# Two-block MetaFormer on 8 cores: bulk loads on ScalarE's queue, four small-tap buffers, and a ring of neighbours moved in groups of 31 blocks

## The chip, the cores and the metric

The kernel runs on 8 cores of one Trainium2 chip. The same program runs on all of them; only the order of the batches in a core's inputs differs. The time is that of the slowest core, in microseconds (us) on the device. Each core has TensorE (PE; PEld is its weight load), VectorE (DVE), ScalarE (ACT), GpSimd (POOL) and SyncE (SP). DMAs are issued from SP's queue (q1 in the profile) and from ScalarE's queue (q10), and both feed the core's 16 DMA engines. SPq and ACTq are the issuing sequencers.

## What is computed

The input is x of shape (16, 96, 56, 56) in float32. Four stages follow one another: a depthwise convolution block, a feed-forward block with binarized weights and group-wise quantization, a window attention block, and a mixture of four experts of which two are kept. The change lies in the first:

```python
def _dw_conv_bn(x, w, gamma, beta):
    y = conv_general_dilated(x, w, ..., feature_group_count=C)
    mean = jnp.mean(y, axis=(0, 2, 3), keepdims=True)
    var = jnp.var(y, axis=(0, 2, 3), keepdims=True)
    ...
out = _dw_conv_bn(x, w_large, ...)         # 31 x 31 taps, 96 channels
out = out + _dw_conv_bn(x, w_small, ...)   # 5 x 5 taps
x = x + _L0_conv_ref(_ln_c(x), ...)
```

The statistics of the batch norm run over all 16 images, so every core convolves all 16 images of all 96 channels.

## The kernel before

`norm_statistics` (0 to about 112 us) streams x once for the channel norm. `convolve` (about 112 to 890 us) does both convolutions. `ffn_first`, `ffn_second`, `attention` and `moe` follow, and no line of their own work is touched by the change.

In `convolve` an image is cut into tiles of 8 rows by 16 columns, so a tile's 128 pixels are the partitions, and a channel's 7 x 4 tiles of 16 images are the free dimension. A block is one tile of all 16 images: 16 float16 numbers, 32 bytes. Blocks of one column of tiles stand in a row of 7 plus one blank (`BLOCK_ROW` = 8), and a group of 5 such rows (`GROUP` = 40 blocks) holds one channel's high or low float16 half. A pair of channels has four groups.

The work goes in 48 pairs of channels. For each channel TensorE does 45 matmuls of the 31 x 31 kernel (15 block shifts, three products each; `p_large`, L538 to L540), and then 6 of the 5 x 5 kernel (`p_small`, the same three lines): three on `tile_x` and three on `ring_x`. The second operand of the latter holds, on 112 partitions, the pixels of the ring of width 2 around each tile, which belong to neighbouring tiles. It is filled by DMAs from SBUF to SBUF (`shifted`, L437 to L445): six DMAs for the edges (`edges_moved`; four of 16 partitions with a run of 5344 bytes each, two of 16 partitions with 4832 bytes), and, when these six have landed, four for the corners (`corners_moved`; 4 partitions, 4832 bytes). A run covers all four groups and the blanks between them. `ring_x` has three places (`RING`), so the edges of pair n wait until TensorE has finished pair n-3 (`conv_done`, L451).

SP issues, in program order and for each pair: small taps (five DMAs, L148, two places, `SMALL_RING` = 2, so they wait for `conv_done` of the pair two before), corners (four, L442, behind a wait for the edges to land, L462), one load of a pair of x (`x_c`, 448 KB, L158), edges (six, L442), and now and then others: own images (`x1`, 672 KB for 8 channels, L480), biases (L1320), and at channel 20 the whole set of 15 DMAs of the experts' weights (L1823 to L1829). Whatever waits on SP holds up all that is behind it. ScalarE's queue issues the large taps, two DMAs of 480 KB for each channel (L132, three places), and ScalarE copies results out of PSUM. The first matmul of `p_small` of a pair (L538, `p_small<-tile_x`) waits for the small taps and for all ten moves of the pair.

`staggered` (L14) sets the order: a stage with lag L handles channel s-L at step s.

## Time and profile before

| | us |
|---|---|
| median of 3 runs | 1685.42 (1681.77 to 1690.01) |
| the profiled execution, slowest core | 1684.87 |
| its span, core 2 | 1683.1 |
| spans of the 8 cores | 1659.2 to 1683.1 |

The profile shows one execution on core 2. Busy times of the engines are shares of the span; the granted clock is that of TensorE. The convolution takes some 46% of the span. TensorE's clock over the whole span was 0.939 to 0.949 of full speed on the 8 cores. The rows that matter stand below; a row of a timeline gives its start, its duration, the engine, line and operation, and in brackets how long the engine had been idle before and what ended that.

### The profile page before, as it was taken

What the parts mean: (1) busy time and instruction counts of PE and PEld (TensorE: products, weight loads), DVE (VectorE), ACT (ScalarE), POOL (GpSimd) and SP (SyncE); (2) the same over time, 40 slices, a digit from 0 to 9 for tenths busy, and PEclk for the clock granted to TensorE, in tenths of its full rate; (3) what the DMA queues carried; (4) which work ended last, traced back from release to release, by engine and by line L of the source; (5) the groups of instructions that cost most, each with busy time, mean ns of one, the idle gap of its engine ahead of it and who ended that gap; (6) DMA issues with size and microseconds to landing.
All of it is one profiled execution on the core that took longest, in us unless ns stands there. A gap on an engine that the chain in (4) does not pass through costs nothing. (4 is left out here: it accounts for less than half of the span.)

```text
span 1683.1 us, 33594 instructions; the slowest of 8 cores (1659.2 to 1683.1 us)
## 1 busy us (share of the span) xinstructions
PE 1467.5 (87%) x12114; PEld 983.1 (58%) x12114; DVE 1246.7 (74%) x2647; ACT 1046.5 (62%) x1643; POOL 463.3 (28%) x612
## 2 busy tenths in 40 slices
PE   5857989799899899899986879977989886799998
PEld 2325667576666577667664535535666664466665
DVE  6865667577676577667646988978999995488888
ACT  3534555455555465555544648956888885688886
POOL 5000221212222122212226831102555554111110
PEclk9988999899999999999997989987999997599999
DMA  9998999999999999999960000000000000011212
GB/s 249 249 218 193 206 225 224 211 214 224 208 222 202 215 229 232 213 226 229 210 134 1 1 1 1 1 1 2 3 3 3 3 2 2 16 55 55 55 55 59
DMA packets 77958, 204.01 MB, mean 121 GB/s; under 512 B 17204, under 2 KB 36344, under 8 KB 77618
## 3 DMA queue, kind: packets, MB, share of 16 engines
q1 hardware_dynamic: 49756, 106.37, 26.6%
q10 hardware_dynamic: 28038, 95.50, 25.6%
q8 instruction: 98, 1.61, 0.4%
q14 instruction: 66, 0.54, 0.1%
HBM read 169.38 MB, written 4.89 MB: 104 GB/s over the span
## 5 line engine op out<-in xcount | busy, mean ns | idle before, releaser
L538 PE MATMUL p_large<-tile_x,p_matrices 128*128 128x240 f16 (+5 forms) x1440 | 430.6, 299 | 13.5 <-DVE p_matrices L684 13.5
L539 PE MATMUL p_large<-tile_x,p_matrices 128*128 128x240 f16 (+5 forms) x1440 | 430.4, 299 | 0.0
L540 PE MATMUL p_large<-tile_x,p_matrices 128*128 128x240 f16 (+5 forms) x1440 | 429.4, 298 | 0.0
L511 POOL TENSOR_TENSOR x<-x,p_small_part 128x336 f32<-128x336 f32 x47 | 43.1, 917 | 582.8 <-ACT p_small_part L648 582.8
L599 ACT ACTIVATE p_matrices<-taps 128x1920 f16<-128x1920 f16 x96 | 172.4, 1796 | 28.5 <-issue 28.5
L538 PEld LDWEIGHTS p_large<-tile_x,p_matrices 128*128 128x128 f16 x1440 | 147.0, 102 | 69.0 <-ACT p_matrices L599 14.2
L692 DVE BATCH_NORM_STATS2 p_part<-p_y 128x6 f32<-128x448 f32 x96 | 60.2, 627 | 170.6 <-PE p_means L578 89.1
L539 PEld LDWEIGHTS p_large<-tile_x,p_matrices 128*128 128x128 f16 x1440 | 142.3, 99 | 55.0 <-issue 3.9
L540 PEld LDWEIGHTS p_large<-tile_x,p_matrices 128*128 128x128 f16 x1440 | 142.4, 99 | 51.7 <-issue 5.0
L1790 POOL TENSOR_TENSOR a_p_lo<-a_p_f,a_p_hi 128x384 f16<-128x384 f32 x128 | 114.3, 914 | 120.3 <-ACT a_p_f L1641 119.6
L621 ACT ACTIVATE p_y<-p_large 128x336 f32<-128x336 f32 x96 | 42.4, 442 | 148.1 <-PE p_large L540 148.1
L684 DVE COPY p_matrices<-taps 128x1920 f16<-128x1920 f16 x96 | 109.4, 1140 | 0.0
L2201 DVE TENSOR_TENSOR m_h_lo<-m_h,m_h_hi 128x1176 f16<-128x1176 f32 x64 | 87.4, 1372 | 21.5 <-ACT m_h_hi L2107 20.5
L2099 ACT ACTIVATE m_h<-m_y 128x1176 f32<-128x1176 f32 x64 | 73.6, 1150 | 42.0 <-PE m_y L2039 38.7
L621 ACT ACTIVATE p_y_small<-p_small 128x336 f32<-128x336 f32 x96 | 44.1, 459 | 80.2 <-PE p_small L540 80.2
L538 PE MATMUL p_small<-tile_x,small_taps 128*128 128x448 f16 x96 | 34.7, 362 | 62.8 <-issue 54.1
L648 ACT ACTIVATE p_small_part<-p_y_small,p_offset,p_gain 128x168 f32<-128x168 f32 x96 | 45.4, 520 | 68.1 <-DVE p_offset L752 68.0
L672 DVE TENSOR_TENSOR tile_x<-p_norm,tile_x 128x896 f16<-128x896 f32 x48 | 52.4, 1092 | 47.4 <-ACT tile_x L587 47.4
L694 DVE BATCH_NORM_STATS2 p_part<-p_y_small 128x6 f32<-128x448 f32 x96 | 60.0, 625 | 29.0 <-ACT p_y_small L622 28.8
L274 PE MATMUL p_total<-p_x_in,ident 128*128 128x448 f32 x136 | 61.1, 594 | 21.1 <-DMA p_x_in<-in_x_tile 21.0
L2107 ACT ACTIVATE m_h_hi<-m_h 128x1176 f16<-128x1176 f32 x64 | 75.1, 1182 | 1.0
L2037 PE MATMUL m_y<-m_t_hi,w_hi 98*128 98x392 f16 x192 | 65.7, 342 | 9.3 <-ACT m_h L2099 9.3
(354 smaller groups left out, 4019.0 us busy)
## 6 DMA issues: line engine op xcount, KB each, us to landing
taps<-lines ACTq DMA_DIRECT2D x186, 480.0 KB, 9.0
x_c<-in_x_tile SPq DMA_DIRECT2D x48, 448.0 KB, 9.0
p_ring_x<-tile_x SPq DMA_DIRECT2D x192, 83.5 KB
m_gates<-gates SPq DMA_DIRECT2D x16, 588.0 KB, 4.9
p_x_in<-in_x_tile SPq DMA_DIRECT2D x20, 448.0 KB, 8.3
x<-in_x_own SPq DMA_DIRECT2D x12, 672.0 KB, 10.4
p_ring_x<-tile_x SPq DMA_DIRECT2D x96, 75.5 KB
p_x_in<-in_x_tile SPq DMA_DIRECT2D x20, 336.0 KB, 9.8
```

Source lines behind the costliest of these rows:

```text
L274: mm = pe.matmul(total[:, 0:COLS], ident[:], x_in[:, n % XRING, c], start=(n + c == 0), stop=False)
L538: pe.matmul(out, t_hi, hi, start=first, stop=False)
L539: pe.matmul(out, t_hi, lo, start=False, stop=False)
L540: return pe.matmul(out, t_lo, hi, start=False, stop=last)
L599: act.activation(spread_to(c, 0), every_shift(c, 0), ACT.Copy).then_inc(hi_spread, 1)
L621: act.activation(image_first(to, WHOLE), by_image(source, WHOLE), ACT.Copy).then_inc(done, 1)
L684: dve.tensor_copy(spread_to(c, 1), every_shift(c, 1)).then_inc(lo_spread, 1)
L1790: pool.tensor_tensor(p_lo[:, u, bank].rearrange("p h q -> p (h q)"), p_f[:, u, bank], p_hi[:, u, bank].rearrange("p h q -> p (h q)"), ALU. ...
L2037: pe.matmul(o, w1_hi[:, cols], t_hi[0:BIASED, g % KEPT, :], start=True, stop=False)
L2099: act.activation(h[:, u], y1[:, :, 0:TILE], ACT.Gelu, scale=1.0 / W_SCALE).then_inc(active[u], 1)
L2107: act.activation(h_hi[:, n % KEPT], h[:, u], ACT.Copy).then_inc(hi_made[u], 1)
L2201: dve.tensor_tensor(h_lo[:, n % KEPT], h[:, u], h_hi[:, n % KEPT], ALU.subtract).then_inc(lo_made[u], 1)
```

## The change

Seven edits, all around `convolve`:

1. `shifted` moves only the 31 blocks of each group that hold data (`GROUP_BLOCKS`), in four runs of 992 bytes for each partition, and the edges' four longer moves are cut to the same form. GpSimd sets the blanks of `ring_x` to zero once, at the start, and SP waits for that (`ring_cleared`).
2. The loads of x pairs move from SP to ScalarE's queue, right behind `halves`.
3. The loads of own images move from SP to ScalarE's queue, in 24 pieces of 4 channels, issued earlier.
4. Small taps have four places. They are loaded one pair earlier, and wait for the pair four before.
5. Corners come at lag `MOVE`, which leaves them between the edges of their pair and those of the next one.
6. The experts' 15 DMAs are issued in five parts of three, at channels 17 to 25.
7. The scaling of the experts' weights on VectorE starts at channel 36, not 32.

```diff
-RING_BLOCKS = 3 * GROUP + (CBLOCKS - 1) * BLOCK_ROW + RBLOCKS
-RING_RUN = (RING_BLOCKS + 2 * BLOCK_ROW) * B
+GROUP_BLOCKS = (CBLOCKS - 1) * BLOCK_ROW + RBLOCKS
+RING_RUN = (4 * GROUP + BLOCK_ROW) * B
-SMALL_RING = 2
+SMALL_RING = 4
+SMALL_FIRST = 2
-X1_CHUNK = 8
+X1_CHUNK = 4
...
-        PREPARE, MOVE, SPREAD, CONVOLVE, MOMENTS, VARIANCE, FINISH = 0, 1, 3, 4, 5, 6, 7
-        EXPERTS_LOADED, EXPERTS_HALVED = 20, 32
+        PREPARE, MOVE, X1_LOADED, SPREAD, CONVOLVE, MOMENTS, VARIANCE, FINISH = 0, 1, 2, 3, 4, 5, 6, 7
+        EXPERTS_LOADED, EXPERTS_HALVED = (17, 19, 21, 23, 25), 36
...
-        def shifted(eng, n, to, source, first, count, step, from_block, to_block, length):
+        def shifted(eng, n, to, source, first, count, step, from_block):
...
-            eng.dma_start(bass.AP(ring_x[:].tensor, ring_x[:].offset + to[0] * per_to + n % RING * RING_RUN + to_block * B,
-                                  [[to[1] * per_to, count], [1, length * B]]),
+            eng.dma_start(bass.AP(ring_x[:].tensor, ring_x[:].offset + to[0] * per_to + n % RING * RING_RUN + BLOCK_ROW * B,
+                                  [[to[1] * per_to, count], [GROUP * B, 4], [1, GROUP_BLOCKS * B]]),
                           bass.AP(source[:].tensor, source[:].offset + first * per + at + from_block * B,
-                                  [[step * per, count], [1, length * B]])).then_inc(x_moved[n % RING], 16)
+                                  [[step * per, count], [GROUP * B, 4], [1, GROUP_BLOCKS * B]])).then_inc(x_moved[n % RING], 16)
...
             def load_next_small_taps(n):
-                if n + SMALL_RING < PAIRS:
-                    sp.wait_ge(conv_done, 2 * n + 2)
-                    load_small_taps(sp, small_lines, channel_buffers, n + SMALL_RING)
+                if n >= SMALL_FIRST:
+                    before(sp, conv_done, 2 * (n - SMALL_RING) + 2)
+                    load_small_taps(sp, small_lines, channel_buffers, n)
...
-            staggered(C, [(end_of_pair(lambda n: corners_moved(sp, n)), MOVE + 1), (first_of_pair(load_next), MOVE), (first_of_pair(lambda n: edges_moved(sp, n)), MOVE), (load_rest, MOMENTS),
-                          (end_of_pair(load_next_small_taps), MOMENTS)])
+            sp.wait_ge(ring_cleared, 2)
+            staggered(C, [(first_of_pair(load_next_small_taps), PREPARE), (end_of_pair(lambda n: corners_moved(sp, n)), MOVE),
+                          (first_of_pair(lambda n: edges_moved(sp, n)), MOVE), (load_rest, MOMENTS)])
...
+            pool.memset(ring_x[:, :, 0:BLOCK_ROW * B], 0.0).then_inc(ring_cleared, 1)
+            between = ring_x[:, :, (GROUP - 1) * B:]
+            pool.memset(bass.AP(between.tensor, between.offset, [list(between.ap[0]), [RING_RUN, RING], [GROUP * B, 4], [1, (BLOCK_ROW + 1) * B]]),
+                        0.0).then_inc(ring_cleared, 1)
...
+            staggered(C, [(first_of_pair(halves), PREPARE), (first_of_pair(load_next), PREPARE), (spread_high, SPREAD), (end_of_pair(finish), FINISH),
+                          (copy_large, CONVOLVE), (copy_small, CONVOLVE), (load_next_taps, SPREAD), (load_x1, X1_LOADED),
+                          (end_of_pair(deviation), VARIANCE)])
```

On SP, in the steady part of `convolve`, a round of the kernel before reads as follows (from the corners of one pair to the corners of the next; `small_taps1` is the second of two places):

```order
L442 DMA p2_ring_x<-p2_ring_x 4x2416 x4
L158 DMA x_c<-in_x_tile 128x896
L442 DMA p2_ring_x<-tile_x 16x2672 x4
L442 DMA p2_ring_x<-tile_x 16x2416 x2
L148 DMA small_taps1<-small_lines 128x1x512
L148 DMA small_taps1<-small_lines 40x1x512 x2
L148 DMA small_taps1<-small_lines 16x1x512 x2
L442 DMA p2_ring_x<-p2_ring_x 4x2416 x4
```

The same round of the changed kernel:

```order
L443 DMA p2_ring_x<-p2_ring_x 4x4x496 x4
L443 DMA p2_ring_x<-tile_x 16x4x496 x6
L149 DMA small_taps3<-small_lines 128x1x512
L149 DMA small_taps3<-small_lines 40x1x512 x2
L149 DMA small_taps3<-small_lines 16x1x512 x2
L443 DMA p2_ring_x<-p2_ring_x 4x4x496 x4
```

The x pair has left the round, the moves have four runs for each partition, and the small taps between edges and corners are those of the pair after.

On ScalarE, from one pair's `p_small` copies to the next channel's spread (`tile_x<-p_norm` makes the high halves of a pair, `p_matrices` spreads large taps), the kernel before has:

```order
L622 ACTIVATE p_y_small<-p_small,p_in_tile 128x112
L132 DMA taps<-lines 128x1x1920 x2
L638 ACTIVATE p_dev<-p_wvar,p_eps 128x4
L587 ACTIVATE tile_x<-p_norm 128x2x4x112
L599 ACTIVATE p_matrices<-taps 128x1920
```

and the changed kernel has:

```order
L631 ACTIVATE p_y_small<-p_small,p_in_tile 128x112
L133 DMA taps<-lines 128x1x1920 x2
L647 ACTIVATE p_dev<-p_wvar,p_eps 128x4
L584 ACTIVATE tile_x<-p_norm 128x2x4x112
L159 DMA x_c<-in_x_tile 128x896
L608 ACTIVATE p_matrices<-taps 128x1920
```

One issue of 448 KB now stands ahead of every second spread of large taps; an issue of `x<-in_x_own 128x672` stands behind the taps of every fourth channel.

## Rows read from the trace of the kernel before

**Rows 1.** The page: span, and DMA busy share in 40 slices.

```profile
span 1683.1 us, 33594 instructions; the slowest of 8 cores (1659.2 to 1683.1 us)
...
DMA  9998999999999999999960000000000000011212
```

**Rows 2.** Busy time by stretch: PE, PEld, DVE, ACT, POOL; granted clock, DMA share, GB/s.

```profile
140.00:880.00 740.00, 685.90 (x4871) 490.31 (x4868) 491.54 (x1076) 397.88 (x649) 170.79 (x271) 0.97 0.96 215
```

**Rows 3.** Timeline of PE: first matmul of the 5 x 5 kernel, five pairs.

```profile
135.21 0.54 PE L538 MATMUL p_small<-tile_x,small_taps 128*128 128x448 f16 x1 [8.74 <-DMA p_ring_x<-p_ring_x]
...
330.30 0.54 PE L538 MATMUL p_small<-tile_x,small_taps 128*128 128x448 f16 x1 [8.82 <-issue]
...
618.01 0.35 PE L538 MATMUL p_small<-tile_x,small_taps 128*128 128x448 f16 x1
...
632.25 0.35 PE L538 MATMUL p_small<-tile_x,small_taps 128*128 128x448 f16 x1
...
880.41 0.35 PE L538 MATMUL p_small<-tile_x,small_taps 128*128 128x448 f16 x1
```

**Rows 4.** Waits of PE in 120 to 840 us: us in total, times, longest.

```profile
PE p_small L538 <- issue: 49.8, 17, 8.8
```

**Rows 5.** Waits of SP's sequencer, whole span: us in total, times, longest.

```profile
SPq L442 <- DMA p_ring_x<-tile_x: 184.1, 46, 9.6
...
SPq L148 <- PE p_small L540: 2.4, 4, 0.9
```

**Rows 6.** Timeline of SP, one round of one pair.

```profile
512.89 2.54 SPq L442 DMA_DIRECT2D p_ring_x<-p_ring_x  x4
515.48 0.44 SPq L158 DMA_DIRECT2D x_c<-in_x_tile  x1
516.03 5.03 SPq L442 DMA_DIRECT2D p_ring_x<-tile_x  x6
521.10 3.97 SPq L148 DMA_DIRECT2D small_taps<-small_lines  x5
529.53 2.54 SPq L442 DMA_DIRECT2D p_ring_x<-p_ring_x  x4
```

**Rows 7.** Instructions of the tile ring_x: min/median/max ns, first and last start.

```profile
L442 SPq DMA_DIRECT2D p_ring_x<-p_ring_x x192: 584/603/1204, 130.7 to 866.6; - x192
```

**Rows 8.** DMA queues in 140 to 880 us: packets, MB, share of 16 engines.

```profile
q10 hardware_dynamic: 26480, 90.39, 55.6%
q1 hardware_dynamic: 35100, 67.57, 39.7%
```

**Rows 9.** The same, 599 to 602 us (mostly ring moves, q1 alone).

```profile
q1 hardware_dynamic: 168, 0.49, 100.0%
```

**Rows 10.** The same, 605 to 609 us, then q1 in 618 to 623 us (mostly small taps).

```profile
q10 hardware_dynamic: 256, 0.87, 81.0%
q1 hardware_dynamic: 236, 0.22, 23.3%
...
q1 hardware_dynamic: 147, 0.17, 16.7%
```

**Rows 11.** Issue durations in ns, min/median/max: 64 partitions with one run, with four.

```profile
L213 SPq DMA_DIRECT2D p_x_in<-in_x_tile x20: 465/466/2987, 18.5 to 89.9; - x20
...
L215 SPq DMA_DIRECT2D p_x_in<-in_x_tile x20: 585/599/3164, 19.1 to 90.5; - x20
```

**Rows 12.** Timeline of SP: first issue of the experts' weights, and what follows them.

```profile
305.27 0.58 SPq L1824 DMA_DIRECT2D m_first<-in_ew  x1
...
318.91 3.61 SPq L148 DMA_DIRECT2D small_taps<-small_lines  x5
```

**Rows 13.** ScalarE's longest wait in 120 to 840 us, and large taps to landing.

```profile
ACT p_y L621 <- PE p_large L540: 137.1, 46, 4.5
...
DMA to landing us min/median/max: 5.0/9.2/17.1
```

**Rows 14.** GpSimd's memset of 8112 float16 on 128 partitions, ns.

```profile
L266 POOL MEMSET tile_x<- x1: 6855/6855/6855, 16.4 to 16.4; 128x8112 f16 x1
```

More of the change, by code:

```diff
@@ L223, in _ @@
                 load_taps(sp, lines, channel_buffers, c)
-            for n in range(1, SMALL_RING):
+            for n in range(1, SMALL_FIRST):
                 load_small_taps(sp, small_lines, channel_buffers, n)
@@ L465, in corners_moved @@
                 for to, first, right in ((side * SIDE, edge + (TC - EDGE) * EDGE, 1), (edge + TC * EDGE, edge, -1)):
[L466 removed]
+                    shifted(eng, n, (to, 1), ring_x, first, EDGE * EDGE, 1, BLOCK_ROW + BLOCK_ROW * right)
         @block.sync
         def _(sp):
[L470 to L474 removed]
             def load_rest(c):
[L478 to L482 removed]
+                if c in EXPERTS_LOADED:
+                    experts.load(sp, EXPERTS_LOADED.index(c))
                 if c in BIASES_PLACED:
@@ L589, in halves, with load_next, load_x1 @@
                     high_of(0)
+            def load_next(n):
+                if n + PLACES < PAIRS:
+                    act.wait_ge(centred, n + 1)
+                    load_pair(act, x_tile, channel_buffers, n + PLACES)
+            def load_x1(c):
+                if c % X1_CHUNK == 0:
+                    n = c // X1_CHUNK
+                    act.dma_start(x1[:, n * X1_CHUNK:(n + 1) * X1_CHUNK, :], x_own[n]).then_inc(x1_loaded[n % 2], 16)
             def spread_high(c):
@@ L1820, in moe_weights, with load @@
         sem(f"m0_{n}") for n in ("loaded", "scaled", "halved", "step", "drawn"))
-    def load(sp):
-        for e in range(EXPERTS):
+    def load(sp, e):
+        if e < EXPERTS:
             sp.dma_start(first[0:C, e * HID:(e + 1) * HID], w1[e]).then_inc(loaded, 16)
```

25 lines of the change are left out of this document (7 added, 18 removed).

## The prediction

> **What bounds the kernel now.** I read the page's slices first [rows 1]: the DMA engines are busy nine tenths or more up to about 880 us, through the channel norm and the whole convolution, and hardly at all after it. The change touches only the convolution, so I look there. In 140 to 880 us TensorE is busy 685.9 of 740 us, and the DMA engines 96% [rows 2]. Two resources near their limit do not yet say which one sets the pace, so the next view is TensorE's timeline, cut to the first 5 x 5 matmul of each pair [rows 3]. Where TensorE does not wait, two such matmuls are 632.25 - 618.01 = 14.24 us apart. Over all 47 steps they take 880.41 - 135.21 = 745.2 us, or 15.86 each; 47 x 14.24 would be 669.3. So 75.9 us are lost against a TensorE that never waits, and all of it at this one instruction: 17 waits of 49.8 us in 120 to 840 us [rows 4], besides the first one of 8.74 us [rows 3]. The rest of the 75.9 us is the pace after a wait: the matmul after an idle of 8.8 us lasts 0.54 us, not 0.35 [rows 3]. TensorE never waits for the large taps.
>
> That matmul needs small taps and the ten ring moves, all issued by SP. SP waited for TensorE 4 times, 2.4 us in all, but 46 times, 184.1 us, for its own edges to land before it could issue the corners [rows 5]. So SP is never ahead. One round of it [rows 6]: corners 2.54 us, the x pair 0.44, edges 5.03, small taps 3.97, then a wait from 525.07 to 529.53; 16.6 us in all. From the first corners at 130.7 to the last at 866.6 [rows 7], 47 rounds take 735.9 us, 15.66 each. **The pace is SP's round of 15.66 us, against 14.24 us of TensorE**, and the longest part of that round is the time to land of the edges, which depends on how much else the 16 DMA engines have.
>
> **The change part by part.** The sum is a new round of SP, at 47 rounds.
>
> *The x pair leaves SP's round.* 0.44 us and the gaps around it, 516.03 - 515.48 = 0.55 us [rows 6]. It also no longer stands ahead of the edges in q1. The bytes remain, in q10. I take -0.55 us; at the other end 0, if the landing alone sets the round.
>
> *Fewer bytes of ring, in more packets.* Before, a pair moves 64 runs of 5344 bytes and 48 of 4832, 574 KB in 112 runs. After, 112 x 4 runs of 992 bytes, 444 KB in 448 runs. What a byte costs on q1: in 140 to 880 us, 39.7% of 16 engines for 740 us is 4700 engine-us for 67.57 MB, 14.4 bytes per ns and engine [rows 8]. In a stretch of mostly ring moves it is 48 engine-us for 0.49 MB, 10.2 bytes per ns [rows 9]. In stretches of mostly small taps, whose runs are 1024 bytes and thus nearest to the new ones, 0.22 MB take 14.9 engine-us (14.8 bytes per ns) and 0.17 MB take 13.4 (12.7) [rows 10]. Now: 574 / 14.4 / 16 = 2.49 us of every engine per pair, or 3.52 by the price of rows 9. After: 444 / 14.8 / 16 = 1.88 to 444 / 12.7 / 16 = 2.19. The saving lies between 2.49 - 2.19 = 0.30 and 3.52 - 1.88 = 1.64 us. If the new runs cost what rows 9 show, it is 2.49 - 2.72 = -0.23, a loss. I take 0.65 us: most of the time the moves run beside large taps, at the price of rows 8, and only some of it at that of rows 9.
>
> *Ten issues with four runs each.* An issue for 64 partitions with one run takes 466 ns, with four runs 599 ns [rows 11]. Ten such issues stand in the round: at most +1.3 us. The moves have a fourth of those partitions, so I take +0.5; the low end is 0.
>
> *Small taps one pair earlier, four places.* The same five issues. Their wait for TensorE is gone, but it was 2.4 us in all [rows 5], so this buys no time of the round; it lets SP run further ahead once its round is shorter than 14.24 us. Corners at lag `MOVE` keep their neighbours on SP (edges, small taps, corners), so this alone costs and saves nothing; what would be late is the corners behind five more issues, 3.97 us, which stood there before too.
>
> *The experts in five parts.* Before, SP spends 318.91 - 305.27 = 13.6 us on 15 issues between edges and small taps [rows 12], and the next pair begins with a wait of 8.82 us [rows 3]. After, three issues, about 2 us, in each of five rounds, between corners and edges. The wait of 8.82 us goes; some of the 10 us comes back in small pieces. I take -5 us once.
>
> *ScalarE's new issues.* 46 of x and 24 of own images. ScalarE waits 137.1 us for `p_large` alone [rows 13] and is busy 397.9 of 740 us [rows 2], so about 0.45 us more in every 14.24 is covered. If the cover were gone, it would be 46 x 0.45 = 21 us. Large taps land 9.2 us after their issue, at most 17.1 [rows 13], and three places leave them about three channels, 21 us. With 448 KB more in their queue they land later, by one x pair at 215 GB/s [rows 2], 2 us.
>
> *GpSimd's clearing.* 2112 numbers per partition at 6855 / 8112 = 0.85 ns are 1.8 us [rows 14]. It starts at the head of the stage, and SP's first edges must in any case wait for the first pair to be normalized; 0, at most +2 us. The first corners land earlier, since the x pair ahead of them is gone; I take -2 us from the first wait of 8.74 us. VectorE's shifted scaling has one answer: nothing.
>
> *The sum.* The round changes by -0.55 - 0.65 + 0.5 = -0.7 us, to 14.96, still above 14.24: 47 x 0.7 = 32.9 us. With 5 and 2 it is 39.9 us, all on the path, since every later stage starts after this one. The profiled execution took 1684.87 us, its span 1683.1; the median is 1685.42, half a microsecond off. **1684.9 - 39.9 = 1645.0 us.**
>
> **Does the ring's finer cut lose turns?** In the 4 us of rows 10, q10 had 256 packets and q1 236, completion writes among them, though q10 moved four times the bytes: the queues seem to take turns by packet. The Trainium skill, "DMA: Bandwidth & Descriptors", section "Queues, rings and completion order", says that an engine goes round the queues that have work, one packet of descriptors at a time. The counts above agree with it; by the rule the ring's 448 packets need 448 turns where 112 did before, which would make the third rival below, 1706 us, the outcome rather than 1645.
>
> **The rivals.**
>
> *TensorE becomes the bound.* If the saving on bytes is near its upper end (-1.64), the round is 15.66 - 0.55 - 1.64 + 0.5 = 13.97 us, below 14.24. Then the 75.9 us go, and some 3 us of the first wait: 1606 us. For it: rows 9, and that small taps now lie a pair ahead. Against: DMA engines at 96% have to move the other 2776 KB per pair as before.
>
> *Nothing comes of it.* Edges still land when q10 lets them, and the four-run issues cost the whole 1.3 us: -0.55 - 0.3 + 1.3 = +0.45, less 7 us once, and anything between that and -0.2 per round; 1676 to 1694, say 1684 us.
>
> *Lost turns: slower.* In q1 each engine now has 28 ring runs per pair, not 7, and the small taps' 15 beside them. Each turn can cost a q10 packet first: 55.6% of 16 engines x 740 us over 26480 packets is 249 ns [rows 8]. The edges alone, 24 runs per engine at 249 + 75 ns, would take 7.8 us to land when q10 always has work; the x pair's 8 and the edges' 6 take 14 turns before, 14 x 249 plus 0.448 MB and 0.486 MB at 14.4 bytes per ns (4.1 us), 7.5 us. That is even. But a corner move goes from 4 runs to 16, and stands behind small taps that wait for turns too. The point from which this decides is a round longer than 15.66 + 7/47 = 15.8 us: +0.6 per round is 47 x 0.6 - 7 = +21 us, 1706 us.
>
> *The loads starve the large taps.* If x pairs and own images in q10 push large taps beyond their 21 us, ScalarE and VectorE wait at `p_matrices` and half of the gain returns: 1665 us. Against it: at most 17.1 us so far [rows 13].
>
> **How the numbers follow.** The sum as worked out, 1628 to 1660: 0.42. TensorE as the bound, 1606: 0.17. Starved taps, 1665: 0.10. Nothing, 1684: 0.15. Lost turns, 1706: 0.16. The likeliest is 1645. To hold 0.8 the range starts at 1603, under the second case, and ends at 1694, so it leaves out the last case. A measurement of this kernel can tell 0.5%, 8.4 us, from no change. Faster than 1677 are the first three cases, 0.69, less 0.01 for their tails; within 1677 to 1694 lies the fourth, 0.15; slower is the last with that tail, 0.17.
>
> **What would show it.** Right: SP's round near 15 us, the edges' wait under 184 us by some 30, DMA share still above 0.93, waits at the 5 x 5 matmul left but shorter, no 8.8 us one near pair 12, no x or ring wait elsewhere. TensorE as the bound: steps of 14.24 us throughout, and SP waiting for `conv_done`. Lost turns: edges that land later than now, q1's share per MB above 69.6 engine-us. Starved taps: waits at `p_matrices` for `taps`. The prediction fails above all if the price of a 992-byte run between SBUF partitions is not near that of the 1024-byte loads from memory, since no row shows such runs.

## The result and the profile after

| | before | after |
|---|---|---|
| median, us | 1684.12 | 1678.96 |
| the profiled execution | 1684.87 | 1675.6 |
| its span, slowest core | 1683.1 | 1673.8 |
| spans of the 8 cores | 1659.2 to 1683.1 | 1645.8 to 1673.8 |

Twenty runs of each, side by side, give a ratio of 0.996 [0.9941, 0.9979], or about -7 us. Forecast were -40 us. The gain is there, but under the 0.5% that was named as the bound of a change that counts. The medians are over all runs, some of them in a slower state in which the cores of one die show a lower clock, and the ratios are of fast runs alone.

The page of after, its span and the DMA share in 40 slices, which answer to [rows 1]:

```profile
span 1673.8 us, 33608 instructions; the slowest of 8 cores (1645.8 to 1673.8 us)
...
DMA  9998999989999989899940000000000000011111
```

Where all slices of the convolution but one read 9 before, several now read 8. The same stretch as in [rows 2], with the same columns:

```profile
140.00:880.00 740.00, 692.43 (x4928) 496.00 (x4927) 499.47 (x1091) 400.21 (x656) 175.01 (x277) 0.97 0.93 205
```

The DMA share has fallen from 0.96 to 0.93, and TensorE is busy 6.5 us more. Much of that fall is not in the steady part. The loads now end earlier, and in 820 to 880 us of before and then of after the share is:

```profile
820.00:880.00 60.00, 55.70 (x399) 39.85 (x397) 34.45 (x85) 31.04 (x50) 14.07 (x24) 0.97 0.77 170
```

```profile
820.00:880.00 60.00, 60.00 (x445) 44.07 (x443) 37.24 (x97) 33.03 (x57) 16.73 (x27) 1.00 0.58 138
```

TensorE's timeline, the same first matmul of the 5 x 5 kernel as in [rows 3] (start, duration, idle before it and what ended that):

```profile
135.31 0.54 PE L535 MATMUL p_small<-tile_x,small_taps 128*128 128x448 f16 x1 [7.45 <-DMA p_ring_x<-p_ring_x]
...
311.07 0.53 PE L535 MATMUL p_small<-tile_x,small_taps 128*128 128x448 f16 x1 [7.62 <-issue]
...
676.70 0.54 PE L535 MATMUL p_small<-tile_x,small_taps 128*128 128x448 f16 x1 [6.80 <-issue]
...
872.76 0.35 PE L535 MATMUL p_small<-tile_x,small_taps 128*128 128x448 f16 x1
```

47 steps take 872.76 - 135.31 = 737.45 us, 15.69 each, against 15.86. So the waits are fewer and nearly as long. The waits of TensorE in 120 to 840 us, which answer to [rows 4] (total, times, longest):

```profile
PE p_small L535 <- issue: 47.4, 11, 8.2
```

And those of SP for the edges, which answer to [rows 5]:

```profile
SPq L443 <- DMA p_ring_x<-tile_x: 197.5, 42, 8.8
```

This is the row that speaks against the forecast: 197.5 us, not "under 184 us by some 30". SP waits longer for the edges than before. Rounds of SP now (start, duration, issues), which answer to [rows 6]:

```profile
641.23 2.78 SPq L443 DMA_DIRECT2D p_ring_x<-p_ring_x  x4
644.12 4.52 SPq L443 DMA_DIRECT2D p_ring_x<-tile_x  x6
648.68 3.63 SPq L149 DMA_DIRECT2D small_taps<-small_lines  x5
660.29 2.77 SPq L443 DMA_DIRECT2D p_ring_x<-p_ring_x  x4
663.18 3.89 SPq L443 DMA_DIRECT2D p_ring_x<-tile_x  x6
```

The first of these rounds has an idle stretch of 660.29 - (648.68 + 3.63) = 7.98 us in which SP waits for edges; the one in [rows 6] had 529.53 - (521.10 + 3.97) = 4.46 us. And the corners issued at 660.29 let TensorE go on at 676.70 only [the timeline of TensorE above], 676.70 - (660.29 + 2.77) = 13.6 us after the last of them was issued.

The slowest core is one of eight, and another one in each profile. The timelines of all eight, of the same matmul and of the corners on SP, give means that are steadier. In the table: the step of TensorE from pair to pair (47 of them), its idle time at that matmul (us in all, the first wait left out), and SP's round from corners to corners. These are worked out from the timelines of one profiled execution each; they will serve to read the runs.

| kernel | median us | ratio [95%] | step | idle | SP's round |
|---|---|---|---|---|---|
| before | 1684.12 | 1 | 15.77 | 50.2 | 15.61 |
| after | 1678.96 | 0.996 [0.9941, 0.9979] | 15.45 | 38.4 | 15.29 |
| e1 | 1702.66 | 1.0104 [1.0061, 1.0148] | 16.02 | 57.3 | 15.86 |
| e2 | 1661.98 | 0.9889 [0.9850, 0.9927] | 15.18 | 29.1 | 15.05 |
| e3 | 1630.77 | 0.9690 [0.9655, 0.9726] | 14.54 | 8.2 | |
| e4 | 1696.86 | 1.0083 [1.0055, 1.0110] | 15.98 | 56.7 | |
| e5 | 1680.65 | 0.9931 [0.9900, 0.9963] | 15.28 | 32.1 | 15.10 |
| e6 | 1669.56 | 0.9909 [0.9879, 0.9939] | 15.41 | 34.6 | 15.23 |
| e7 | 1679.52 | 0.9968 [0.9939, 0.9998] | 15.51 | 40.0 | 15.38 |
| e8 | 1660.36 | 0.9864 [0.9826, 0.9903] | 15.15 | 28.1 | 14.97 |
| e9 | 1705.15 | 1.0142 [1.0110, 1.0174] | 16.22 | 61.9 | |
| e10 | 1671.81 | 0.9961 [0.9925, 0.9996] | 15.57 | 37.9 | |
| e11 | 1664.71 | 0.9881 [0.9841, 0.9921] | 15.27 | 26.9 | |
| e12 | 1663.90 | 0.9900 [0.9865, 0.9935] | 15.36 | 31.4 | |
| e13 | 1641.28 | 0.9740 [0.9708, 0.9772] | 14.83 | 18.4 | 14.67 |
| e14 | 1635.38 | 0.9721 [0.9704, 0.9737] | 14.77 | 16.2 | 14.54 |
| e15 | 1649.15 | 0.9812 [0.9798, 0.9826] | 14.92 | 20.9 | 14.75 |
| e16 | 1646.18 | 0.9799 [0.9780, 0.9818] | 15.01 | 13.2 | |
| e17 | 1639.48 | 0.9760 [0.9739, 0.9782] | 14.78 | 13.4 | 14.58 |
| e18 | 1641.26 | 0.9748 [0.9706, 0.9791] | 14.73 | 15.1 | 14.47 |

Each ratio is against the kernel before on the same chip (medians there of 1679 to 1684 us). The median of a few runs moves more than the ratio does, so the ratios decide.

A second table takes the round of SP apart. The traces hold every write to the semaphore of a pair's ring moves, so they show when its edges and its corners have landed, and every DMA packet with its time. "Issuing" runs from SP's first corner issue to the end of its last edge issue, "edges" from there to the landing of the last edge, "late" from there to the next corner issue; the three make up the round. "Corners" runs from the last corner issue to the landing of the last corner. "Work" is the time of all DMA packets of a pair, divided by 16 engines, and the share is work over step. All are means of the eight cores in us, over pairs 4 to 46 (work: 4 to 45); the last pairs, which run faster, are left out, so the rounds are 0.1 to 0.3 us longer than in the first table.

| kernel | issuing | edges | late | round | corners | work | share |
|---|---|---|---|---|---|---|---|
| before | 7.59 | 8.00 | 0.22 | 15.82 | 6.06 | 15.27 | 0.963 |
| after | 7.49 | 8.02 | 0.10 | 15.61 | 7.19 | 14.95 | 0.961 |
| e1 | 7.06 | 9.09 | 0.04 | 16.19 | 8.72 | 15.56 | 0.961 |
| e2 | 7.85 | 7.21 | 0.21 | 15.28 | 5.79 | 14.72 | 0.966 |
| e5 | 8.19 | 7.03 | 0.05 | 15.26 | 5.33 | 14.82 | 0.968 |
| e6 | 8.24 | 7.11 | 0.05 | 15.39 | 5.37 | 14.74 | 0.961 |
| e7 | 7.31 | 8.16 | 0.17 | 15.63 | 7.28 | 15.06 | 0.964 |
| e8 | 7.71 | 7.25 | 0.23 | 15.19 | 5.36 | 14.70 | 0.967 |
| e13 | 7.74 | 6.89 | 0.20 | 14.83 | 4.79 | 14.45 | 0.974 |
| e14 | 6.68 | 7.71 | 0.44 | 14.82 | 5.39 | 14.72 | 0.996 |
| e15 | 6.14 | 8.76 | 0.14 | 15.05 | 7.33 | 14.75 | 0.985 |
| e17 | 5.86 | 7.66 | 1.19 | 14.71 | 7.11 | 14.53 | 0.989 |
| e18 | 6.81 | 7.79 | 0.08 | 14.68 | 5.49 | 14.54 | 0.989 |

Three things are to be read here. SP issues the corners within 0.3 us of the last edge's landing in 94% to 96% of the rounds of before, after and e2, so its round is issuing plus landing, as the forecast had it. TensorE's waits hang on that: all 127 waits at the first 5 x 5 matmul of before on the eight cores (the first pair left out), and all 93 of after, end within 0.3 us of the landing of the pair's last ring move, so it is never the small taps that come last. And the DMA engines' work alone is 14.5 to 15.6 us for a pair, in every kernel more than TensorE's 14.24.

### The profile page after: what moved, and what is told of

Its sections match the earlier page's. It is cut to its first block and busy times, and to the rows that moved or that the text cites. A ratio compares the mean times of both kernels' runs of the same rounds, so it can differ in the third digit from the quotient of the medians.

```text
span 1673.8 us, 33608 instructions; the slowest of 8 cores (1645.8 to 1673.8 us)
## 1 busy us (share of the span) xinstructions
PE 1463.6 (87%) x12114; PEld 980.6 (59%) x12114; DVE 1250.8 (75%) x2647; ACT 1046.7 (63%) x1643; POOL 465.2 (28%) x614
## 3 DMA queue, kind: packets, MB, share of 16 engines
q1 hardware_dynamic: 57532, 70.79, 18.4%
```

## The experiments

Two theories run through them. **W**: the pace is SP's chain, one round of issues plus the wait for the edges, as the forecast had it. **H**: some of the 16 DMA engines are the bound, those that carry a DMA of few partitions (the corners are moves of 4), and a wait of SP or TensorE is only where that shows. A third, **E** in the forecasts, is that the work summed over all 16 engines is the bound. Beside them stands the question which of the seven edits gains and which gives back.

### Which edit gained, which gave it back

**e1** is after with the old long runs (and without the clearing); **e2** is before with the finer cut and the clearing alone. The core of the edit, in the one direction or the other:

```diff
-                                  [[to[1] * per_to, count], [GROUP * B, 4], [1, GROUP_BLOCKS * B]]),
+                                  [[to[1] * per_to, count], [1, length * B]]),
```

> The changed kernel with the ring moved as before: runs of 5344 and 4832 bytes that cover the blanks, no clearing by GpSimd; loads on ScalarE's queue, four small-tap buffers and the experts in parts stay. Theory A (turns): the finer cut saves 0.44 us of DMA work per engine and pair, but gives it back as landing time, since 448 packets take turns with ScalarE's queue; then this kernel is as fast as the changed one or faster, ratio to the kernel before 0.990 to 0.996, and corners land within about 8 us. Theory B (bytes): the finer cut carried the gain; then the ratio is 0.998 to 1.005 and SP's round is back at 15.6 us.

> The kernel before with the finer cut of the ring alone: four runs of 992 bytes for each partition and the blanks set once. Theory A (turns): ratio to the kernel before 1.000 to 1.010, SP's round 15.6 us or longer, corners up to 12 us in landing. Theory B (bytes): ratio 0.985 to 0.993, SP's round about 15.2 us.

Measured: e1 1.0104, about 17 us slower than before; e2 0.9889, about 19 us faster. Of e1 and then of e2, SP's wait for the edges:

```profile
SPq L443 <- DMA p_ring_x<-tile_x: 257.0, 46, 13.1
```

```profile
SPq L442 <- DMA p_ring_x<-tile_x: 144.2, 44, 9.7
```

Against 184.1 us before [rows 5]. So the finer cut is a gain, of 1.1% alone and of 1.0104 - 0.996 = 1.4% beside the other edits, and the other edits together cost 0.7% to 1.0%. The forecast gave those a gain of 0.55 us per round. Theory B (bytes) holds for both; e1 is slower than even its upper end of 1.005.

**e3** is after without the corners from the fourth pair on (the output lacks them); **e4** is after with the corners taken straight from `tile_x` in eight moves of 2 partitions, so that nothing waits for the edges.

```diff
-            eng.wait_ge(x_moved[n % RING], MOVES * 16 * (n // RING) + EDGES * 16)
...
+                    for col in range(EDGE):
+                        shifted(eng, n, (to + EDGE * col, 1), tile_x, (col_at + col) * TR + row_at, EDGE, 1,
+                                LEAD + down + BLOCK_ROW * right)
```

> The changed kernel without the four corner moves from the fourth pair on, so the outermost 4 x 4 ring pixels of later pairs are those of an earlier pair and the 5 x 5 convolution is computed from wrong corners. SP then never waits for its own edges. If the chain edges, wait, corners sets the pace, TensorE becomes the bound: steps of 14.24 us, ratio 0.955 to 0.965. If the work of the DMA engines sets it, only the corners' share goes (0.3 us of 15.3 per pair): ratio 0.985 to 0.99.

> The changed kernel with the corners taken straight from the tile, by eight moves of two partitions instead of four of four partitions out of the ring; they need no wait for the edges. All of the ring's data moves as before, and SP issues four DMAs more per pair (2.6 us). If SP's wait for its own edges sets the pace, SP's round falls to its issues (about 12 us), TensorE becomes the bound, and the ratio is 0.955 to 0.97. If the work of the DMA engines sets it, the ratio stays at 0.99 to 1.00 and TensorE still waits at the first 5 x 5 matmul, with SP well ahead.

Measured: e3 0.969, between the two forecasts; e4 1.0083, above both. In e3 the packets of a pair take 14.78 us of every engine (share 1.02 of a step of 14.53), so there the DMA engines are full and their own work is what is left. In e4 SP no longer waits for edges, 14 issues in one go:

```profile
502.34 3.61 SPq L149 DMA_DIRECT2D small_taps<-small_lines  x5
506.00 9.75 SPq L443 DMA_DIRECT2D p_ring_x<-tile_x  x14
515.79 3.61 SPq L149 DMA_DIRECT2D small_taps<-small_lines  x5
```

and still TensorE waits 59.8 us, of e4:

```profile
PE p_small L535 <- issue: 59.8, 14, 7.9
```

But e4 is no clean test. SP issues for 14.4 us of every pair there, against 10.4 in after (means of the eight cores), which is by itself more than TensorE's 14.24, and some issues are held up:

```profile
L443 SPq DMA_DIRECT2D p_ring_x<-tile_x x672: 567/622/4681, 116.5 to 873.4; - x168
```

And its corners, moves of 2 partitions, land 11.0 us after the last is issued, where those of after take 7.2. So e4 does not tell whether the wait set the pace. The DMA queues of e4 in 610 to 612 us, where little but ring moves and small taps that are behind is under way (packets, MB, share of 16 engines):

```profile
q10 hardware_dynamic: 19, 0.06, 7.7%
q1 hardware_dynamic: 42, 0.04, 5.2%
```

12.9% of 16 engines is two engines, as many as a corner move of e4 has partitions. The semaphore says the same of all kernels: a ring move of 16 partitions writes it 16 times, one of 8 partitions 9 times, of 4 partitions 5 times and of 2 partitions 3 times, the one extra write at the issue (114 writes for a pair of e14, 116 of e2 and after, 120 of e4). So a corner move lands in as many parts as it has partitions. The Trainium skill, "DMA: Bandwidth & Descriptors", section "Why a DMA increments its semaphore by 16 and not by 1", says that a DMA from SP uses the largest k up to 16 that divides the slowest dimension of both sides, and always the lowest-numbered k engines. The stretch and the counts agree with it as to how many. By the rule the corners of every pair lie on the same four engines, 0 to 3, and in e4 on the same two; which engines they are no trace here shows.

### Does it matter whose queue the loads are in?

**e5** is after with the x pairs back on SP, **e6** with x pairs and own images back, **e7** after with two places of small taps loaded where they were, **e8** is e2 with the corners alone as long runs.

```diff
-                          (first_of_pair(lambda n: edges_moved(sp, n)), MOVE), (load_rest, MOMENTS)])
+                          (first_of_pair(load_next), MOVE), (first_of_pair(lambda n: edges_moved(sp, n)), MOVE), (load_rest, MOMENTS)])
...
-            staggered(C, [(first_of_pair(halves), PREPARE), (first_of_pair(load_next), PREPARE), (spread_high, SPREAD), (end_of_pair(finish), FINISH),
+            staggered(C, [(first_of_pair(halves), PREPARE), (spread_high, SPREAD), (end_of_pair(finish), FINISH),
```

> The changed kernel with the loads of x pairs back on SP, between corners and edges; own images stay on ScalarE's queue, four small-tap buffers and the finer cut stay. The finer cut alone gave 0.989, the whole change 0.996, so something else in the change costs 0.7%. If it is the x pairs in ScalarE's queue, which now take turns against the ring moves (theory C), the ratio is 0.986 to 0.991 and SP waits about 145 us for its edges, not 197. If it is not, the ratio stays at 0.994 to 0.999.

> The changed kernel with both kinds of loads back on SP, own images in 12 pieces as before; the four small-tap buffers, the order of small taps, and the experts in parts stay. By theory C, with own images sharing the blame, the ratio is 0.982 to 0.989. If the small taps' new place or the experts in parts cost the 0.7% (theory D), it stays at 0.994 to 0.999, since only those and the finer cut are left.

> The changed kernel with small taps in two places, loaded as before, behind a wait for the pair two before. Theory C: four places gain little, as SP is rarely ahead of TensorE; ratio 0.994 to 1.000, like the changed kernel. Theory D (the small taps' new place costs): ratio 0.986 to 0.991.

> The kernel with the finer cut alone (ratio 0.989), with its four corner moves as one long run of 4832 bytes for each of four partitions again, so 16 runs for 64; edges in groups. If lost turns are what makes the corners slow to land, this is faster than the finer cut alone, 0.983 to 0.987. If the bytes count, it is slower by the corners' share, 0.989 to 0.992.

Measured: e5 0.9931, e6 0.9909, e7 0.9968, e8 0.9864; e5 and e6 lie between their two forecasts, e7 is as by theory C, and e8 is as by lost turns, though its interval reaches over both. Putting the loads back gives 0.3% and 0.5%; the interval of e5 overlaps that of after, that of e6 just does not. The landings say it more plainly (second table): in e5 and e6 edges land 7.0 and 7.1 us after their last issue and corners 5.3 and 5.4, as in e2, and in after and e7, with the loads in ScalarE's queue, 8.0 to 8.2 and 7.2 to 7.3. Four places of small taps are worth nothing that can be seen (0.9968 against 0.996). Long corner runs cannot be told from short ones (e8 against e2, overlapping intervals). e6 has everything of after but the queue of its loads, and stands within the interval of e2: what after gave back lies in the queue of the loads, for the most part.

### SP's chain against the few DMA engines

**e9** is before with the corners issued by ScalarE, so that SP never waits for edges; **e10** is e2 with the same; **e11** is after with the same; **e12** is e2 with the same, long corner runs, four places of small taps and the experts in five parts.

```diff
-            staggered(C, [(end_of_pair(lambda n: corners_moved(sp, n)), MOVE + 1), (first_of_pair(load_next), MOVE), (first_of_pair(lambda n: edges_moved(sp, n)), MOVE), (load_rest, MOMENTS),
+            staggered(C, [(first_of_pair(load_next), MOVE), (first_of_pair(lambda n: edges_moved(sp, n)), MOVE), (load_rest, MOMENTS),
...
-                          (copy_small, CONVOLVE), (load_next_taps, SPREAD), (end_of_pair(deviation), VARIANCE)])
+                          (copy_small, CONVOLVE), (load_next_taps, SPREAD), (first_of_pair(lambda n: corners_moved(act, n)), MOVE + 1), (end_of_pair(deviation), VARIANCE)])
```

> The kernel before with nothing changed but the engine that issues the corners: ScalarE, behind the large taps of the channel two steps after the pair's first, so that SP no longer waits for its own edges. All bytes and packets are those of before; the corners go through ScalarE's queue. Theory W (the chain edges, wait, corners on SP sets the pace): SP waits for TensorE instead, waits at the first 5 x 5 matmul nearly vanish, ratio to the kernel before 0.96 to 0.98. Theory E (the work of the DMA engines, 96% busy, sets the pace): the same bytes, so 0.995 to 1.005.

> As the last, with the finer cut of the ring (all moves in groups of 31 blocks); loads of x and own images on SP. Theory W: TensorE is the bound here already, so the finer cut adds little: 0.96 to 0.975. Theory E: 0.985 to 0.99, as with the finer cut alone.

> The changed kernel with the corners issued by ScalarE. Theory W: 0.96 to 0.975, also with the loads in ScalarE's queue, unless the corners are then held up behind them (theory C): then 0.975 to 0.99. Theory E: 0.99 to 1.00.

> Loads on SP, four small-tap buffers, experts in parts, edges in groups, corners as long runs and issued by ScalarE: all that has helped so far. Theory W: at or below the best of the others, 0.955 to 0.97, with the steps of TensorE at 14.24 to 14.5 us. Theory E: 0.983 to 0.99.

Measured: 1.0142, 0.9961, 0.9881, 0.9900. Theory W missed e9, e10 and e12 and, without its rider on held-up corners, e11; theory E missed e9 and e10, which are slower, and e11, which is faster. Of e9, SP's longest wait in the stage, and ScalarE's in 120 to 840 us:

```profile
SPq L148 <- PE p_small L540: 336.8, 44, 14.2
```

```profile
ACT p_matrices L599 <- DMA p_ring_x<-p_ring_x: 135.0, 43, 6.8
```

SP is now ahead of TensorE and waits for it, 336.8 us in place of 2.4 [rows 5], and the kernel is 1.4% slower. But the wait for the edges is not gone, it has changed its engine: the second row is ScalarE held, 135.0 us in all, until the edges have landed, and the corners then stand in the queue of the large taps, where they land 9.6 us after their issue, not 6.1 (means of the eight cores). TensorE's waits in e9 are still at the 5 x 5 matmul (58.2 us of them). **So e9 does not test W**: it shows that SP being free is not enough, and not what the chain is worth. The same holds for e10, e11, e12 and e16, in which ScalarE waits 147.1, 178.1, 166.7 and 136.6 us for the edges. e11 gains all the same. There SP's queue holds ring and small taps only, and putting the corners in ScalarE's gains 0.8% on after; the stretch of 140 to 840 us of e11:

```profile
140.00:840.00 700.00, 667.37 (x4780) 476.18 (x4778) 482.88 (x1056) 387.02 (x640) 170.36 (x270) 0.99 1.00 217
```

So in after, where corners are slow to land in SP's queue (7.2 us in the mean, 13.6 in the timeline above), moving them pays, and from before and e2, where they take 6.1 and 5.8 us, it only costs, 1.4% and 0.7%. In e11 the DMA engines are full: 15.40 us of work in a step of 15.27.

**e13** and **e14** are made to test H, with corners in SP's chain as before. e13 is e2 whose corner moves carry one of the four groups from the fourth pair on (the rest of the corners is missing), so the same instructions and waits with a fourth of the bytes (a corner issue is a little shorter, 609 ns in place of 660). e14 is e2 with the ring's partitions in another order (column, side, row), so that the corners are two moves of 8 partitions, not four of 4; same bytes, same number of runs. The small taps then need seven loads, not five.

```diff
-                                  [[to[1] * per_to, count], [GROUP * B, 4], [1, GROUP_BLOCKS * B]]),
+                                  [[to[1] * per_to, count], [GROUP * B, groups], [1, GROUP_BLOCKS * B]]),
```

```diff
-                    shifted(eng, n, (side * SIDE + EDGE * EDGE + row, EDGE), tile_x, first + row, TC, TR,
+                    shifted(eng, n, (2 * EDGE * EDGE + EDGE * side + row, 2 * EDGE), tile_x, first + row, TC, TR,
...
-            for side in range(2):
-                edge = side * SIDE + EDGE * EDGE
-                for to, first, right in ((side * SIDE, edge + (TC - EDGE) * EDGE, 1), (edge + TC * EDGE, edge, -1)):
-                    shifted(eng, n, (to, 1), ring_x, first, EDGE * EDGE, 1, BLOCK_ROW + BLOCK_ROW * right)
+            for to, first, right in ((0, 2 * TC * EDGE, 1), (2 * (TC + EDGE) * EDGE, 2 * EDGE * EDGE, -1)):
+                shifted(eng, n, (to, 1), ring_x, first, 2 * EDGE * EDGE, 1, BLOCK_ROW + BLOCK_ROW * right)
```

> The kernel with the finer cut alone (ratio 0.989), whose corner moves carry only the first of the four groups from the fourth pair on, so three quarters of the corners are those of an earlier pair and the 5 x 5 convolution is computed from them. Instructions, waits and their order are all as with the finer cut alone. Theory H (the DMA engines that carry the corners, few of the 16, are the busiest and set the pace): their load falls by 12 runs of about 75 ns, 0.9 us of each pair, so the step of TensorE falls from 15.2 to 14.4 to 14.7 us, ratio 0.96 to 0.972. Theory W (the chain edges, wait, corners): the chain is as long as before, 0.985 to 0.99.

> The kernel with the finer cut alone, with the ring's partitions in another order (column, side, row), so that two corners of the same shift lie side by side: two moves of 8 partitions for four of 4, and the small taps of the rows above and below in four loads of 20 partitions for two of 40. SP issues 15 ring moves and small taps per pair as before, the same bytes and packets. Theory H: the corners spread over twice as many engines, so the busiest loses 8 runs, 0.6 us per pair: ratio 0.97 to 0.98. Theory W: the chain only loses what two issues cost, 1.3 us shifted to the other side of the wait: 0.983 to 0.99.

Measured: e13 0.974, e14 0.9721, against 0.9889 of e2. The stretch of 140 to 820 us of e2, and then of e14, with the columns of [rows 2]:

```profile
140.00:820.00 680.00, 648.57 (x4606) 463.86 (x4604) 478.34 (x1025) 378.29 (x620) 162.73 (x258) 0.97 0.97 216
```

```profile
140.00:820.00 680.00, 657.32 (x4730) 473.70 (x4729) 488.41 (x1053) 387.80 (x635) 167.90 (x266) 0.98 1.01 223
```

The same bytes per pair at 223 GB/s, not 216, and a DMA share of 1.01, not 0.97. In e3, without corners, the share reads 0.99 to 1.03 on the eight cores, too. (A share over 1 says that the packets' times overlap a little; it is no exact measure.) So in e14 the DMA engines have almost no idle time left, 14.72 us of work in a step of 14.78, with the same work for a pair as in e2. SP's wait for the edges fell too, from 144.2 us in e2, in e14:

```profile
SPq L441 <- DMA p_ring_x<-tile_x: 103.2, 43, 7.4
```

That looks like H, but the second table says otherwise. e14 has two corner issues fewer ahead of the edges and two small-tap issues more behind them, so issuing ahead of the landing fell by 7.85 - 6.68 = 1.17 us, and two more issues pass while SP would else be waiting. The edges themselves land later than in e2, 7.71 us after their last issue and not 7.21. Of the 1.17 us the round kept 15.28 - 14.82 = 0.46. This can be read as a shorter chain, as by W. The forecast by W (0.983 to 0.99) was too small for it: issues behind the wait's start run while SP would wait anyhow, so the two leave the round altogether. Spreading the corners over eight engines was changed by the same edit, and no run has the one without the other, so what it is worth is not shown.

e13 came out between its two forecasts. It has its 0.45 us of the round from 7.85 - 7.74 = 0.11 us less of issuing and from edges that land 7.21 - 6.89 = 0.32 us sooner. By H the four engines were to lose 0.9 us each; 48 runs fewer at 76 ns (below), spread over all 16 engines, are 0.23 us. So the saving is nearer that of the mean engine than that of four full ones. **H is not shown by these runs**, and where it was forecast in numbers (0.96 to 0.972 for e13) it came out too large. In e3 the last 6 of the 96 landings of a pair's edges, as many as one engine has, come 5.6 us after the rest, with no corners at all; what holds that engine is not known.

### What is left

**e15** is after with e14's order of partitions, **e16** the same with corners on ScalarE, **e17** is e14 with the x pair issued behind the edges, **e18** is e14 with four places of small taps and the experts in five parts, loads on SP. The edit of e17:

```diff
-            staggered(C, [(end_of_pair(lambda n: corners_moved(sp, n)), MOVE + 1), (first_of_pair(load_next), MOVE), (first_of_pair(lambda n: edges_moved(sp, n)), MOVE), (load_rest, MOMENTS),
+            staggered(C, [(end_of_pair(lambda n: corners_moved(sp, n)), MOVE + 1), (first_of_pair(lambda n: edges_moved(sp, n)), MOVE), (first_of_pair(load_next), MOVE), (load_rest, MOMENTS),
```

> The changed kernel with the same other order of the ring's partitions. Theory H: 0.978 to 0.988, as against 0.996 of the changed kernel. Theory W: 0.992 to 0.998.

> The last with the corners issued by ScalarE (0.988 with the old order of partitions, DMA engines at 100%, SP free). Both limits are eased at once: by theory H with the chain off SP, TensorE is nearly the bound, 0.96 to 0.975. If the work summed over all 16 engines is the limit, nothing is gained by spreading it: 0.985 to 0.99.

> The kernel of eight-partition corners with loads on SP (ratio 0.972), its x pair issued behind the six edges and not ahead of them. The same issues, bytes and queues. If the x pair ahead of the edges only fills the time in which SP issues them, the edges land no earlier without it, and the x pair now stands ahead of the corners: ratio 0.975 to 0.985. If it delays the edges, as the prediction took it, the ratio is 0.965 to 0.97.

> Eight-partition corners, all ring moves in groups, loads of x and own images on SP, and of the change the four small-tap buffers and the experts in parts. Those two gave no gain that could be told while SP was never ahead (0.991 with them, 0.989 without). Now SP waits for TensorE more often, so running ahead may count: 0.965 to 0.971 if it does, 0.971 to 0.976 if not.

Measured: 0.9812, 0.9799, 0.9760, 0.9748. e15 is as by H and e16 between its two forecasts; e17 and e18 came as in the cases "no earlier" and "if not". The new order of partitions gains 1.5% in after as it does in e2 (1.7%), and after's other edits still cost 0.9% beside it (0.9812 against 0.9721). e15 and e18 differ in nothing but the queue and pieces of the loads, and e18 is faster by 0.6% with intervals apart: the second clean test of that edit after e6. With this order it no longer matters who issues the corners (e16 against e15, overlapping intervals). Of e17, SP's waits for TensorE and for the edges:

```profile
SPq L147 <- PE p_small L542: 82.5, 34, 4.8
...
SPq L441 <- DMA p_ring_x<-tile_x: 64.0, 22, 6.5
```

SP waits less for the edges, 64.0 us in place of 103.2, but they land no sooner: 7.66 us after their last issue, against 7.71 in e14. The issuing ahead of them is shorter by 0.82 us, and SP now comes late to the corners instead (0.75 us more), as it waits 82.5 us for TensorE. The corners, now behind the x pair, land after 7.1 us in place of 5.4. The time does not fall (0.976 against 0.9721). So the x pair ahead of the edges delayed them by nothing that can be seen but its own issue, and near TensorE's 14.24 us a shorter round of SP no longer buys time. e18 is not to be told from e14 by its interval.

The fastest kernel of all that compute the right output is **e14**: before, with the finer cut and the new order of partitions (corners of 8), and the loads left on SP; 1635.38 us, 0.9721 [0.9704, 0.9737].

## Why the prediction was wrong, step by step

**The x pair leaves SP's round, -0.55 us.** This is the step that failed, and it turned the result. Against e2, which has the same finer cut, the issuing of after is shorter by 7.85 - 7.49 = 0.36 us, but its edges land 8.02 - 7.21 = 0.81 us later after their last issue, and its round is longer, by 0.33 us in the second table and 0.24 in the first. The forecast priced what SP is rid of, took for its other end "0, if the landing alone sets the round", and put at nothing what the loads do in the queue they go to ("The bytes remain, in q10"). The price of that is shown twice by one edit alone, e6 against after (0.5%) and e18 against e15 (0.6%); e7 clears the small taps; e5, e1 against before and e15 against e14 fit, though the last two carry other edits too. That the ring lands later with the loads in q10 is measured: 8.0 to 9.1 us in after, e1 and e7, 7.0 to 7.2 in e2, e5 and e6. Why it does is argued only: each engine then has more of the large transfers in the other queue when a ring run's turn comes. The forecast had this in its third rival, with the x pair on the wrong side of the account: the seven runs fewer ahead of the edges were counted, the fuller q10 was not.

**What bounds the kernel.** Where TensorE loses its time was right, at this one matmul, and a free step is still 14.24 us. That the pace is SP's round of issues and one landing was right as a description: in every kernel that keeps the chain, issuing plus landing is the round to within 0.5 us, e17 apart. The forecast left out a floor that its own rows give. A share of 0.96 of a step of 15.86 us is 15.2 us of work for each DMA engine and pair [rows 2, rows 3], already more than TensorE's 14.24. Its round of 14.96 us is the work that after in fact has, 14.95: it would have needed engines that never idle. And the landing is not a fixed term: in e14, with 1.17 us less of issuing ahead of it, it was 0.50 us longer. Whether the chain or the engines' work is the first limit of before is open, since the shares of before, after and e2 are equal (0.961 to 0.966) and the step moves with the work; e14, with the work of e2 and a shorter chain, shows that 0.4 us or more of e2's step was not work.

**Fewer bytes of ring, -0.65 us.** Right in sign. e2 gives 15.61 - 15.05 = 0.56 us for the saving less the issues' cost, where 0.65 - 0.5 = 0.15 was forecast, and the edges land 8.00 - 7.21 = 0.79 us sooner. The price was well bounded. The queues of after in 140 to 880 us, which answer to [rows 8]:

```profile
q10 hardware_dynamic: 35992, 118.06, 70.2%
q1 hardware_dynamic: 42346, 32.98, 21.8%
```

0.218 x 740 x 16 / 32.98 = 78.3 engine-us per MB, or 12.8 bytes per ns and engine, within the 12.7 to 14.8 taken from [rows 10]; the threshold of 69.6 that was named for lost turns was thus set where the forecast's own price would pass it. q1 carries small taps too; by the packets themselves a run of 992 bytes takes 76 ns, 13.0 bytes per ns. The engines' work for a pair fell by 15.27 - 14.72 = 0.55 us in e2, of which the ring's own packets are 2.5 - 2.2 = 0.3 us; the rest stays unexplained. The rule of turns by packet that was quoted from the Trainium skill ("DMA: Bandwidth & Descriptors", section "Queues, rings and completion order") was given 1706 us for this edit. The measurement decides: four times the ring's runs, alone in e2, gave -1.1%, and long corner runs in e8 changed nothing that can be told. That one packet in the profile's count is one turn was the prediction's own step; by the section of the Trainium skill just named a turn takes a whole packet of descriptors.

**Ten issues with four runs, +0.5.** Right within its bounds, a little high. The ring moves of after, in ns (min/median/max), which answer to [rows 7]:

```profile
L443 SPq DMA_DIRECT2D p_ring_x<-tile_x x288: 582/607/1624, 118.5 to 849.2; - x144
...
L443 SPq DMA_DIRECT2D p_ring_x<-p_ring_x x192: 645/660/1176, 129.5 to 858.0; - x192
```

A corner takes 660 ns, not 603 [rows 7], and an edge 607, not 590: 4 x 57 + 6 x 17 ns = 0.33 us.

**GpSimd's clearing, 1.8 us.** Right as to the clearing:

```profile
L495 POOL MEMSET p_ring_x<- x1: 417/417/417, 113.8 to 113.8; 112x384 f16 x1
L497 POOL MEMSET p_ring_x<- x1: 1542/1542/1542, 114.1 to 114.1; 112x1728 f16 x1
```

1.96 us, done at 115.7, and SP's first edges start at 118.5. The -2 us taken from the first wait is wrong. On the slowest cores it fell from 8.74 to 7.45 us, but these are two cores; over all eight its mean rose from 4.7 to 7.8 us.

**Small taps and experts, 0 and -5 us.** For the small taps right: e7 against after, no difference. For the experts nothing can be seen: the wait of 8.82 us near pair 12 is gone, but after has one of 7.62 us at 311.07 in its place, and e18 against e14 shows no gain. The row of one wait was read as a debt that ends with its cause; with DMA engines 96% busy, it may be that the same work only came due at another time.

**The sum.** Finer cut -0.56, the other edits +0.24: -0.32 us of a round on the mean core, 47 x 0.32 = 15 us, less 3 for the longer first wait, and the spans of the eight cores fell by 12.0 us in the mean (1673.7 to 1661.7). The slowest core of each profile, which is what counts, gained 47 x (15.86 - 15.69) = 8 us, and the runs say 7.

**The rivals.** TensorE as the bound: steps of 14.24 us throughout appeared nowhere, though e3 comes to 14.54. Starved taps: no wait for `taps` or for x is in the trace of after; they land 8.5 us after their issue in the median. "Nothing comes of it", 1676 to 1694, is what came, but by another way than it was built: its terms were a small saving and dear issues, while the saving was large and the move to the other queue took it back. The number of this rival being near is thus luck. Its chance of 0.15 was too low, since the sum had an unmeasured term, the loads' new place, with its whole weight on one side.

## What to carry to other kernels

A load that costs its sequencer half a microsecond is not a debt: moving it to the queue of the large transfers may make the small, urgent moves wait longer than it saved, so price the queue it goes to as well as the one it leaves. Before you take a gap to the compute engine for winnable, multiply the DMA share by the step: here that gives 15.2 us against TensorE's 14.24, and the difference can only be won by fewer or cheaper bytes. And when an experiment takes a wait off one engine, look where the wait went before you call the theory refuted.

## What was not expected of the hardware

Runs of 992 bytes between SBUF partitions took 76 ns in the mean in after, 13.0 bytes per ns and engine, and the small taps' loads of 1024 bytes beside them 80 ns, 12.8; the runs of 5344 bytes of before took 371 ns, 14.4. So the finer cut, which moves 23% fewer bytes, gave back little of them to its shorter runs. That a DMA of few partitions is carried by as few engines shows in the writes to its semaphore (5 for 4 partitions, 3 for 2). That some engines fall behind the rest shows where the others have nothing left, in after at 676.6 to 678.6 us:

```profile
q1 hardware_dynamic: 87, 0.07, 11.6%
q10 hardware_dynamic: 19, 0.05, 7.2%
```

18.8%, three engines' worth. TensorE, idle for 6.80 us, was let go at 676.70, when the last corner had landed at 676.61; what is left in this stretch is the rest of the next pair's edges and small taps, the last edge landing at 679.56.
